# Score weights and deviations moved off the ends of stage one, and a first expert layer in 512-column matmuls

## What was changed

- **Score weights.** PE turns the 16 blocks of W_seq at its very start (into `wseqT`); DVE and ACT evict two banks each; then PE multiplies them with `a_blocks`, a1 and a2 laid out block by block (8 columns), 16 small fp32 products ahead of the adj turns of tile 0 (`weigh_scores`). `times_a` and the sums are gone from DVE and POOL. a1 and a2 come by eight small loads that ACT issues. x tile 0 is loaded first, W_seq in two halves after it, the router weights after all tiles, with a semaphore of their own.
- **Deviations.** In two parts, tiles 0 to 11 (`EARLY`) and 12 to 15 (`LATE`), computed on DVE between the last tiles, with the power on POOL in place of ACT's square root. ACT loads the table of Exp at its start. Scores of the early tiles are scaled ahead of the last product.
- **Order at the end.** ACT evicts the scores of tile 15 ahead of its `seq`; PE turns the scores before `bmax`; s1T is stored in two halves; neg_b and steep_b come before the exponents; PE runs 26 products with the identity that nobody reads (`keep_awake`) ahead of head 0; the fill of `slots_dram` follows the first two `a_row` loads.
- **First expert layer.** `xT_hi` and `xT_lo` lie side by side in `xT`; `w1_hi` is multiplied with both in one matmul of 512 columns, `w1_lo` with the high part in one of 256. A group takes two of six banks (a ring of three). ACT copies the small half to `h_sum`, DVE adds the other half, and both gelus read `h_sum`, one group later.

```diff
@@ sync @@
-            sp.dma_start(wseq_sb[:], W_seq.rearrange("(k p) n -> p k n", p=P)).then_inc(wseq_in, 16)
-            for i, a in enumerate((a1, a2)):
-                sp.dma_start(a_bc[:, i, :], a.rearrange("(o d) -> o d", o=1).broadcast_to([P, DH])).then_inc(a_in, 16)
-            sp.dma_start(router_sb[:], router_w.rearrange("(k p) e -> p k e", p=P)).then_inc(a_in, 16)
+            load_x(0, 0)
+            for half in range(2):
+                s = slice(half * DK // 2, (half + 1) * DK // 2)
+                sp.dma_start(wseq_sb[:, s, :], W_seq.rearrange("(k p) n -> p k n", p=P)[:, s, :]).then_inc(wseq_in[half], 16)
+            load_adj(0, 0)
...
+            sp.dma_start(router_sb[:], router_w.rearrange("(k p) e -> p k e", p=P)).then_inc(router_in, 16)
+            for q, ready in ((slice(0, 2 * N // 4), 2), (slice(2 * N // 4, N), 4)):
+                sp.wait_ge(s1T_ready, ready)
+                sp.dma_start(s1T_dram[:, q], s1T[:, q]).then_inc(s1T_out, 16)
+            sp.wait_ge(s1T_out, 32)
+            sp.wait_ge(seq_last, 1)
...
+            load_a(0, 0)
+            load_a(1, 1)
             sp.wait_ge(consts, 8)
             sp.dma_start(slots_dram.rearrange("(n p) r -> p n r", p=P),
@@ gpsimd @@
-            for i in range(2, 4):
-                times_a(pool, i).then_inc(wa_products, 1)
+            for n, s in enumerate((EARLY, LATE)):
+                pool.wait_ge(var_ready, n + 1)
+                pool.tensor_tensor(newton[1][:, s], newton[0][:, s], half_power[:, s], ALU.pow).then_inc(dev_ready, 1)
@@ scalar @@
+            for n, a in enumerate((a1, a2)):
+                for g in range(HEADS4):
+                    act.dma_start(a_blocks[g * DH:(g + 1) * DH, n, g:g + 1], a.rearrange("(d o) -> d o", o=1)).then_inc(a_in, 16)
+            act.wait_ge(consts, 8)
+            act.activation(row_sum[:, 0:1], ident[:, 0:1], ACT.Exp).then_inc(exp_table, 1)
...
+            for b in range(2, DK):
+                act.wait_ge(wseq_turned, b + 1)
+                act.activation(wseqT[:, b, :], ps[:, WSEQT_BANKS[b], :], ACT.Copy).then_inc(wseqT_rest, 1)
...
-            act.wait_ge(var_ready, 1)
-            act.activation(newton[1][:], newton[0][:], ACT.Sqrt).then_inc(dev_ready, 1)
+            evict_scores(T - 1, last).then_inc(seq_ready, 1)
             for g in range(4):
                 act.wait_ge(s1_turned, g + 1)
                 act.activation(s1T[:, g * 512:(g + 1) * 512], ps[0:H, g, :], ACT.Copy).then_inc(s1T_ready, 1)
+            evict_seq(T - 1, last).then_inc(seq_last, 1)
...
+            def gelus(e, g):
+                act.wait_ge(h_sum_ready, e * GP + g + 1)
+                for dst in (h_raw, h_hi):
+                    ins = act.activation(dst[:, 2 * g:2 * g + 2, :], h_sum[g % RING][:], ACT.Gelu_apprx_tanh)
+                ins.then_inc(h_hi_ready, 1)
...
                     act.wait_ge(h_product, e * GP + g + 1)
-                    for dst in (h_raw, h_hi):
-                        ins = act.activation(dst[:, 2 * g:2 * g + 2, :].rearrange("p a b -> p (a b)"), ps[:, g % 4, :], ACT.Gelu_apprx_tanh)
-                    ins.then_inc(h_hi_ready, 1)
...
+                    b = BANKS[g % RING]
+                    act.activation(h_sum[g % RING][:], ps[:, b:b + 2, C:2 * C], ACT.Copy).then_inc(h_small_ready, 1)
+                    if g > 0:
+                        gelus(e, g - 1)
                     if g % 2 == 0:
                         first_part(w2_hi[g // 2], w2_raw[g // 2], w2_in[g // 2], e)
@@ vector @@
+                        for b in range(2):
+                            dve.wait_ge(wseq_turned, b + 1)
+                            copy(wseqT[:, b, :], ps[:, WSEQT_BANKS[b], :]).then_inc(wseqT_ready, 1)
...
+                        dve.wait_ge(score_weights, 1)
+                        copy(wcat_hi[:, :, :, HC:HC + H], ws).then_inc(w_score_hi, 1)
...
+            for t in range(EARLY.stop, T + 2):
+                prepare(t, t % XB)
+                if t == EARLY.stop:
+                    variance(EARLY)
+                if t == EARLY.stop + 1:
+                    inverse_deviation(1, EARLY)
+                if t == T - 1:
+                    variance(LATE)
+                if t == T:
+                    inverse_deviation(2, LATE)
+                    scale_scores(1, EARLY)
...
+                    b = BANKS[g % RING]
+                    dve.wait_ge(h_small_ready, e * GP + g + 1)
+                    dve.tensor_tensor(h_sum[g % RING][:], ps[:, b:b + 2, 0:C], h_sum[g % RING][:], ALU.add).then_inc(h_sum_ready, 1)
+                    if g > 0:
+                        remainders(e, g - 1)
                     if g % 2 == 0:
@@ tensor @@
+            def keep_awake(bank, times):
+                for n in range(times):
+                    pe.matmul(ps[:, bank, 0:P], ident[:], ident[:], start=True, stop=True)
...
+            def weigh_scores():
+                pe.wait_ge(a_in, 16 * 2 * HEADS4)
+                pe.wait_ge(wseqT_ready, 2)
+                pe.wait_ge(wseqT_rest, 2)
...
+                for d in range(DK):
+                    for b in range(DK):
+                        ins = pe.matmul(sums[:, d, :, b * HEADS4:(b + 1) * HEADS4], wseqT[:, b, d * P:(d + 1) * P], a_blocks[:],
+                                        start=True, stop=True, skip_group_check=True)
...
-                    wait(pe, h_ready, e * GP + g - 3)
+                    if g >= RING:
+                        pe.wait_ge(h_sum_ready, e * GP + g - RING + 1)
...
                         for d in range(DK):
-                            ins = product(ps[:, g % 4, (f % 2) * C:(f % 2 + 1) * C], w1_hi[c][:, d, cols], w1_lo[c][:, d, cols],
-                                          xT_hi[k][:, d, :], xT_lo[k][:, d, :], f % 2 == 0 and d == 0, d == DK - 1)
+                            pe.matmul(ps[:, bank, :], w1_hi[c][:, d, cols], xT[k][:, d, :, :].rearrange("p a c -> p (a c)"),
+                                      start=(d == 0), stop=False, skip_group_check=True)
+                            ins = pe.matmul(ps[:, bank, 0:C], w1_lo[c][:, d, cols], xT[k][:, d, 0, :],
+                                            start=False, stop=(d == DK - 1), skip_group_check=True)
```

220 lines of the change are left out of this document (127 added, 93 removed).

## The program it belongs to

```python
def gnn(x, adj, W_seq, a1, a2, W_out, b_out):
    seq = (x @ W_seq).reshape(N, H, DH)
    score1 = jnp.einsum('nhd,d->hn', seq, a1)
    score2 = jnp.einsum('nhd,d->hn', seq, a2)
    scores = leaky_relu(score1[:, :, None] + score2[:, None, :], negative_slope=0.2)
    scores = scores + (1.0 - adj)[None, :, :] * -65500.0
    attn = softmax(scores, axis=-1)
    hidden = jnp.einsum('hij,jhd->ihd', attn, seq).reshape(N, D)
    return elu(hidden @ W_out + b_out)

def ffn(x, router_w, w1, w2):          # top-1 routing, 256 slots an expert
    probs = softmax(x @ router_w)
    expert_idx, gate = argmax(probs), max(probs)
    expert_in = scatter(x)             # E x C x D
    hidden = gelu(jnp.einsum('ecd,edf->ecf', expert_in, w1))
    expert_out = jnp.einsum('ecf,efd->ecd', hidden, w2)
    return expert_out[expert_idx, pos] * gate

x = x + gnn(layernorm(x), adj, ...)
x = x + ffn(layernorm(x), ...)
```

## Baseline

| | us |
|---|---|
| median of 3 runs (lowest, highest) | 970.0 (968.88, 970.86) |
| profiled execution, its own time | 970.82 |
| its span, first to last instruction | 969.1 |
| PE, PEld busy | 896.1 (92%), 846.1 (87%) |
| DVE, ACT, POOL busy | 718.0 (74%), 681.8 (70%), 44.9 (5%) |
| mean granted clock of TensorE | 0.971 |

### Its profile

One profiled execution on the slowest core, in us unless ns is written; L12 is line 12 of the kernel. 1 busy time (PEld: TensorE's weight loads), 2 busy tenths in 40 slices (PEclk: granted clock), 3 DMA queues, 4 the chain that ended last, 5 costly groups with the idle time before them and its releaser, 6 DMA issues.

```text
span 969.1 us, 23808 instructions
## 1 busy us (share of the span) xinstructions
PE 896.1 (92%) x10232; PEld 846.1 (87%) x10232; DVE 718.0 (74%) x1015; ACT 681.8 (70%) x657; POOL 44.9 (5%) x59
## 2 busy tenths in 40 slices
PE   1899489999999999999989947999999999999996
PEld 1899489999999999999978847898989898989895
DVE  6997599999999999998888847837465555556450
ACT  3797599999999999999958764636454554637350
POOL 3000000000000000000000250000000000000000
PEclk9999799999999999999999967999999999999998
DMA  7588211111111111112074272575656565657500
GB/s 273 220 306 289 93 46 45 45 46 46 46 45 46 46 45 46 46 45 100 3 294 184 99 280 90 180 239 187 215 178 228 185 236 173 216 178 239 180 32 14
DMA packets 54188, 133.35 MB, mean 138 GB/s; under 512 B 3890, under 2 KB 3890, under 8 KB 49984
## 3 DMA queue, kind: packets, MB, share of 16 engines
q1 hardware_dynamic: 51536, 124.25, 36.8%
q0 software_dynamic: 2560, 7.75, 2.0%
HBM read 115.69 MB, written 16.97 MB: 137 GB/s over the span
## 4 chain that ended last, share of the span: by engine, by line
PE 71%; ACT 16%; DVE 6%; issue 3%; DMA 2%; POOL 1%; SPq 0%; POOLq 0%; ACTq 0%; DVEq 0%
PE ps L1040 46%; ACT relu L548 15%; PE ps L1104 14%; PE ps L1089 4%; PE ps L1095 3%; PE ps L1035 2%; PE ps L1055 1%; PE ps L1161 1%; DVE both L770 1%; DVE w_times_a L343 1%; DMA router_sb<-in_L_ffn_router_w_dram 1%; DVE w_score L682 1%; ACT both L540 1%; DMA a_row<-s1T_dram 0%; POOL slots_dram L480 0%
## 5 line engine op out<-in xcount | busy, mean ns | idle before, releaser
L1104 PE MATMUL ps<-tables,mask 128*128 128x132 f16 x4096 | 354.5, 223 | 6.9 <-DVE ps L772 4.3
L548 ACT ACTIVATE relu<-a_row,steep_b 128x2048 fp8e4<-128x2048 f32 x176 | 334.8, 1990 | 4.9 <-DMA a_row<-s1T_dram 4.9
L1104 PEld LDWEIGHTS ps<-tables,mask 128*128 128x128 fp8e4 x4096 | 314.9, 98 | 8.6 <-issue 5.5
L1089 PE MATMUL ps<-tables,adjT 128*128 128x132 f16 x1536 | 180.6, 223 | 0.1
L986 DVE TENSOR_TENSOR w_lo<-w_raw,w_hi 128x2048 fp32r<-128x2048 f32 x64 | 144.5, 2287 | 43.8 <-ACT w_hi L595 35.5
L625 ACT ACTIVATE h_raw<-ps 128x512 f32<-128x512 f32 x64 | 38.3, 598 | 165.5 <-PE ps L1040 165.5
L1040 PE MATMUL ps<-xT_hi,w_hi 128*128 128x256 f32 x512 | 146.2, 286 | 1.4 <-DVE xT_lo L992 1.4
L1040 PE MATMUL ps<-xT_hi,w_lo 128*128 128x256 f32 x512 | 146.5, 286 | 0.0
L1089 PEld LDWEIGHTS ps<-tables,adjT 128*128 128x128 fp8e4 x1536 | 145.7, 98 | 0.3 <-issue 0.3
L1040 PE MATMUL ps<-xT_lo,w_hi 128*128 128x256 f32 x512 | 145.5, 284 | 0.0
L822 DVE TENSOR_TENSOR mask<-relu,adjT 128x512 int32<-128x512 int32 x176 | 119.0, 682 | 5.4 <-ACT relu L548 5.3
(11 more groups left out here) (160 smaller groups left out, 1272.1 us busy)
## 6 DMA issues: line engine op xcount, KB each, us to landing
w_raw<-in_L_ffn_w_dram SPq DMA_DIRECT2D x64, 1024.0 KB, 5.3
adj_in<-in_adj_dram SPq DMA_DIRECT2D x16, 1024.0 KB, 5.1
a_row<-s1T_dram SPq DMA_DIRECT2D x16, 1024.0 KB, 4.8
slots_dram<-slot_init SPq DMA_DIRECT2D x1, 4128.0 KB, 18.5
slot_rows<-slots_dram SPq DMA_DIRECT2D x16, 258.0 KB, 2.8
x_in<-in_x_dram SPq DMA_DIRECT2D x16, 256.0 KB, 5.0
rows<-in_x_dram SPq DMA_DIRECT2D x4, 1024.0 KB, 8.9
out_dram<-rows SPq DMA_DIRECT2D x16, 256.0 KB, 2.1
```

Of the source, the lines that this page charges most:

```text
L548: act.activation(relus[n][:], a_row[k][:], ACT.Relu, scale=STEEP, bias=steep_b[:, h, j:j + 1], saturate=False).then_inc(relu_ready, 1)
L1089: ins = pe.matmul(node_ps[:, n, DC:7 * DC].rearrange("p (k b c) -> p k b c", k=2, b=3)[:, :, 0:3:2, :], adjT[:, j, cols].bitcast(F8), tabl ...
L1104: return pe.matmul(node_ps[:, n, at0:at0 + 2 * VC], masks[(h * T + j) % NM][:, cols].bitcast(F8), tables[:, h % NB, j, :], start=first, st ...
```

## A guess before measuring

PE-bound (busy 92%), except two nearly empty stretches, before the first product and after stage one's last. 970.8-6.8-7.0-3.9 = 953.1 for the profiled execution, 952.3 against the median; forecast 952.5, range 945 to 961.

## On the chip

Run time went down by 1.7%.

| | before | after | predicted |
|---|---|---|---|
| median of the runs, us | 970.4 (968.9 to 971.0) | **954.8** (951.05, 954.76, 954.87, 955.65) | 952.5 (945 to 961) |
| ratio, 95% interval | | 0.9834 [0.9817, 0.9852] | 0.982 |
| profiled execution; its span | 970.8; 969.1 | 951.05; 949.3 | 953.1 |
| a second set of five, the same kernel | | 953.3 (952.5 to 955.3), ratio 0.9833 [0.9820, 0.9847] | |

What follows compares the result with a forecast made beforehand.

Steps and rivals of the forecast that it cites:

- The start: Up to the first product: score weights on PE bring it to 22.0 from 28.75, 6.8 us earlier, bounds 4.3 and 8.2.
- most of the 32 passes should be at full clock: Score-weight products at the start: PE works without a gap from 6.9, so weights are ready at 15.5.
- Rival C: Start gives little: small loads of a land late or PE stays at lower clock through all passes; 958, chance 0.15.
- W_seq by 6.9: Start: both halves of W_seq landed by 6.9, x tile 0 ahead of it costing 0.6 us.
- The middle: First product to the last product's end: VectorE's deviation steps between tiles cost nothing, length unchanged at 69.4 us.
- Rival D: More than said: first matmuls at full clock, 512 columns at 0.2250; 945 to 947, chance 0.06.
- The end: Last product to first relu: 9.85 us in place of 16.9; gain taken as 7.0, bounds 5.5 and 7.5.
- Keep_awake ends under the table: Ahead of head 0: 26 identity products take 5.7 us at 0.11 a pass, finishing while VectorE makes table 0.
- The first layer: Experts' first layer: a matmul pair takes 0.352 in place of 0.360, 3.9 us less over 8 experts; bounds nothing and 7.7.
- Rival B: Experts' first layer gives little or nothing, the 512-column matmul's excess growing to 26 ns; 956 to 957, chance 0.15.
- The lockstep rival: First expert layer's sum, gelus, w2_hi, w2_lo loop makes PE wait: 1002, or 979 at half; chance 0.04.
- The small loads: Start: eight loads of a on ACT's queue, issued to about 4.9, land at 10.7, just ahead of use at 10.9.

Runs made afterwards that it cites:

- control: The changed kernel run once more, unaltered, beside the follow-up experiments: 953.3 us (952.5 to 955.3), ratio 0.9833.
- warm start: Changed kernel plus 11 identity products on PE before it waits for W_seq, the 26 later ones kept: 952.1 us (951.3 to 953.9), ratio 0.9806.

## Review

### Why the prediction was right, and where it missed

**The sum.** Three terms, 17.7 us, gave 953.1 for the profiled execution; it took 951.05, and the median of the runs is 954.8, or 953.3 in the second set. What leaves the three chains is what was said, and so is what is left on them. Two steps were wrong: PE's clock during the passes at the start, and the store at the end. Errors of both signs met in the total (the start and the end gave 1.4 less than said, the middle and the experts 3.2 more in that profile), so that it came so near is partly luck.

**The start (said 6.8, bounds 4.3 to 8.2).** The first product came 5.9 us earlier in the first profile, 5.5 in the control's, and 3.0 to 3.3 where the passes took 6.91 (25.4 to 25.8 in five profiles): below the lower bound. The step that failed is "most of the 32 passes should be at full clock". PE did not work without a gap from 6.9: it turned two blocks at 5.1 to 6.6 and stood still for 1.0 to 2.8 us ahead of the rest. Its clock then rose ahead of the passes (and fell in the middle of them), rose during them, or stayed at the lower level to their end; the kernel's code does not fix which. The end 18.0 for the weights, put there as the unlikely one, was passed (12.67+6.91 = 19.6 in the chain shown for the kernel without the loads of a). Rival C, that PE stays at the lower clock through all the passes, is what five of the nine profiles without the warm start show. It was priced at 958 because the small loads were to blame too; they land in time. "W_seq by 6.9" missed by 1.4, since of the queue only what stands ahead was counted: 1.15 of it went when adj, which stands behind, was held back. That the score weights' new place gives the rest is read from the chains of waits; no run puts them back alone.

**The middle (said 0).** It gave 1.7 in both profiles of the changed kernel and 1.1 or more in all others, since the first tile's matmuls now have other work of PE close ahead of them, and the clock rises before them or at their first few. Rival D named that gain; it is no rival but belonged into the sum. The deviations between the tiles cost PE nothing: it is 67.7 us from the first product to E with them and 68.0 in the profile with the deviations at the end.

**The end (said 7.0, bounds 5.5 to 7.5).** 6.5 in the first profile, 6.3 in the control's. All steps up to s1T and all of table 0 are within 0.2 of what was said. The term that was mis-sized is the store, 3.40 for 2.56, and 1.85 to 1.90 in seven of the thirteen profiles. "Keep_awake ends under the table" is true and beside the point: the 26 products were priced in PE's time alone, and by the pattern of the thirteen profiles an instruction load came with them into the store's way. With the short store the relu stands at E+9.3 or E+9.4 and the term is 7.5 to 7.6. Of it, 1.7 is shown to be the deviations' place; what the new order of the rest gives was not tried part by part.

**The first layer (said 3.9).** 4.4 in the pair of profiles that differ in it alone, 4.6 in their medians. 64 pairs take 22.47 us in the changed kernel, 0.3511 each, for 0.352 said; of the 5.35 that expert 0 to the end gave in the first pair of profiles, 1.19 is the first layer of expert 0 alone, over which the clock was granted 0.93 in place of 0.89. Rival B is out. The page "TensorE: Matmul & The Clock Gate" of the Trainium skill, section "Wait — 56ns, not 53.3ns?", whose floor of 2.5 ns a matmul made it 1.3 us, does not agree with these runs, which show more than three times that.

**The lockstep rival (0.04).** It did not happen, and its place was well chosen: the end of sum 5 was said to 0.1 us. Its rule was wrong. "It decides when two groups take over 6.1 us" takes every lengthening as lost; with 0.6 us more a sum, sum 5 moved by only 1.4. VectorE's waits for w_hi (1.11 each in the changed kernel) are idle time in which the rest can have gone. The point from which it decides lies between 0.6 and 1.2 us more a group.

**The small loads.** The last of the eight lands at 10.9 to 11.3 in the profiles with the warm start in which ScalarE issues all of them (10.7 said). In the changed kernel nothing waits for them, and without them nothing else is earlier; behind a warm start they end a wait. By the section "Specifications" of "DMA: Bandwidth & Descriptors" in the Trainium skill a transfer under 512 bytes is a read-modify-write below line rate. That did not show as a cost in the changed kernel: the eight of 128 bytes took 2.7 to 7.2 us to land there, the second half of W_seq (512 KB) 6.56 beside them and 6.82 without them.

**The better version.** 11 products ahead of W_seq and none behind stage one: 950.3 against 953.3 and 954.8. Its runs lie within 2.1 us, those of the changed kernel within 2.8 and 4.6; how much of that spread is the clock's (at the start and in the projection) and how much the store's was not taken apart, as only the profiled executions show either.

### What to carry to other kernels

Price work that only fills an engine by what it may bring with it: instructions are loaded through DMA too, and here, by the pattern of thirteen profiles, such a load met a small store on the critical path. Where an engine starts cold and the chain runs through short products, give it something to do while the first load is on its way, and count the spread of the clock into the range rather than its best case. For a hand-over between engines, lay out a whole period and look for the one hand-over with the least slack; the length of the loop per step says little while somebody in it waits.
